# Splitting the experts' up weights into two fp32r parts, with three fp32r products per f32 product

### What does this kernel compute?

```python
xf = jnp.broadcast_to(xn[..., None, :], (B, S, TOP_K, D)).reshape(-1, D)
ids = idx.reshape(-1)
up = moe_linear(xf, ids, w_up)          # row i gets w_up[ids[i]]: 256 -> 2 * 512
u, gate = jnp.split(up, 2, axis=-1)
h = u * jax.nn.silu(gate)
down = moe_linear(h, ids, w_down)       # 512 -> 256
```

### What was edited?

Each expert's up weights are copied on ACT into an fp32r tensor (high part), and DVE subtracts that from the weights in place (low part). ACT copies experts 0 to 2, 3 to 5, and 6 and 7 at three places at the end of phase A. DVE forms the low part of expert 0 in phase A and those of experts 1 to 7 at the start of phase B; PE's first up product waits for all eight. Per tile, ACT's scaled rows are written as fp32r, DVE forms their low part with two instructions of 128x128, and PE makes three fp32r products where it made one f32 product: 12 matmul calls of 512 columns in place of 4. To make room, large tiles of phase A are carved out of the high part's tensor and of two weight tensors that phase C uses.

```diff
+            w_hi = experts.enter_context(nc.sbuf_tensor("w_hi", [P, E * DC * 2 * HID], F32R))
+            w_lo = w_up[:].bitcast(F32R)
...
+            def high(e):
+                act.copy(v["w_hi_v"][:, e, :], v["w_up"][:].rearrange("p (e n) -> p e n", e=E)[:, e, :]).then_inc(
+                    v["high_done"], 1)
+            act.wait_ge(moe_loaded, 16 * 2 * E)
...
+            for e in range(3):
+                high(e)
             consume(fam["turn2"], "x2T", B - 1, S_BANK[0])
...
+            for e in range(3, 6):
+                high(e)
             act.wait_ge(tables_done, 2)
             act.wait_ge(pads_done, 1)
             pad(act, range(E // 2, E))
+            for e in range(6, E):
+                high(e)
 
             act.wait_ge(mixes_done, 1)
             act.activation(gap[:], gap[:], ACT.Exp).then_inc(mixes_done, 1)
...
             positions(B - 2)
+
+            low_weights(dve, v, 0)
             consume(fam["route"], "rt", B - 1, T_BANK[1])
...
+def low_weights(dve, v, e):
+    dve.wait_ge(v["high_done"], e + 1)
+    dve.tensor_tensor(v["w_lo_v"][:, e, :], v["w_up"][:].rearrange("p (e n) -> p e n", e=E)[:, e, :],
+                      v["w_hi_v"][:, e, :].bitcast(F32), ALU.subtract).then_inc(v["low_done"], 1)
...
-            ins.then_inc(xT_taken, 1)
+            ins.then_inc(xT_high, 1)
...
+        def low_x(i, u):
+            dve.wait_ge(xT_high, i + 1)
+            for c in range(DC):
+                ins = dve.scalar_tensor_tensor(out=xgT_lo[:, u, c * P:c * P + P], in0=X_BANK[:, c * P:c * P + P],
+                                               scalar=ns[:, c:c + 1], in1=xgT[:, u, c * P:c * P + P].bitcast(F32),
+                                               op0=ALU.mult, op1=ALU.subtract)
+            ins.then_inc(xT_taken, 1)
+
+        for e in range(1, E):
+            low_weights(dve, v, e)
+        low_x(0, 0)
...
             if exists(i + 1):
                 gated(i + 1, 1 - u)
+            if exists(i + 2):
+                low_x(i + 2, u)
...
-                for c in range(DC):
-                    ins = pe.matmul(o[:], xgT[:, u, c * P:c * P + P],
-                                    w_up[:, bass.ds(e * (DC * 2 * HID) + (c * 2 * HID + half * HID), HID)],
-                                    start=c == 0, stop=c == DC - 1)
+                passes = [(xgT, w_hi[:], c) for c in range(DC)] + [(xgT, w_lo, c) for c in range(DC)] + [
+                    (xgT_lo, w_hi[:], c) for c in range(DC)]
+                for n, (rows, w, c) in enumerate(passes):
+                    ins = pe.matmul(o[:], rows[:, u, c * P:c * P + P],
+                                    w[:, bass.ds(e * (DC * 2 * HID) + (c * 2 * HID + half * HID), HID)],
+                                    start=n == 0, stop=n == len(passes) - 1)
...
         turn_x(0, 0, 0)
+        pe.wait_ge(v["low_done"], E)
         up(0, 0, expert(0))
```

More of the change, by code:

```diff
@@ L23 @@
 from contextlib import ExitStack
+import math
 import numpy as np
@@ L164, in hold, with __init__, take @@
         self.n += 1
+class Carved:
+    def __init__(self, flat):
+        self.flat, self.at = flat, 0
+    def take(self, *dims):
+        n = math.prod(dims)
+        a = self.flat[:, self.at:self.at + n]
+        self.at += n
+        assert self.at <= self.flat.shape[1]
+        if len(dims) == 2:
+            return a.rearrange("p (a b) -> p a b", a=dims[0])
+        return a.rearrange("p (a b c) -> p a b c", a=dims[0], b=dims[1])
 def build(nc, x, ctxT, g_x, g_f, Wq0, bq0, Wk0, bk0, Wv0, bv0, Wo0, bo0, nscale, w_routerT, w_upT, w_downT,
@@ L197, in build @@
         scattered, padded = sem("scattered"), sem("padded")
+        high_done, low_done = sem("w_up_high_done"), sem("w_up_low_done")
         tables_done = sem("tables_done")
@@ L208, in build @@
             w_dn_v = w_dn[:].rearrange("p (e c h) -> p e c h", e=E, c=HC)
+            w_hi = experts.enter_context(nc.sbuf_tensor("w_hi", [P, E * DC * 2 * HID], F32R))
+            w_lo = w_up[:].bitcast(F32R)
+            w_hi_v, w_lo_v = (a.rearrange("p (e n) -> p e n", e=E) for a in (w_hi[:], w_lo))
             phase_a(nc, locals())
@@ L224, in phase_a @@
         sem = lambda name: ctx.enter_context(nc.semaphore(name))
-        wq, wk, wv = (sb(n, [P, DC, D]) for n in ("wq0", "wk0", "wv0"))
-        wo = sb("wo0", [P, 2, D])
+        early = Carved(v["w_hi"][:].bitcast(F32))
+        w1 = v["w"]
+        late, later_ = (Carved(w1[k][:].rearrange("p c n -> p (c n)")) for k in ("wq", "wk"))
+        wq, wk, wv = (early.take(DC, D) for _ in range(3))
+        wo = late.take(2, D)
         bvs = sb("bvs", [P, 2])
@@ L238, in phase_a @@
         rev = sb("rev", [P, TT, E])
[L239 to L246, removed]
+        xn = early.take(TT, D)
+        xnT = early.take(DC, S)
+        cT = early.take(DC, S)
+        kT = early.take(DC, S)
+        qz = early.take(DC, 2, S)
+        V = early.take(TT, NH, SLOT0)
+        prob = early.take(4, 384)
+        pT = early.take(10, 384)
         nmax = sb("nmax0", [P, 2, TT, 2])
@@ L250, in phase_a @@
         rT = sb("rT0", [P, S], F32R)
-        oT = sb("oT0", [P, 2, S])
-        oTn = sb("oTn0", [P, 2, S])
+        oT = late.take(2, S)
+        oTn = late.take(2, S)
         st = sb("st0", [P, TT, 6])
@@ L258, in phase_a @@
         lnw2 = sb("lnw02", [P, 5, TT])
-        xp = sb("xp", [P, TT, D])
-        xs = sb("xs", [P, TT, D])
-        xt = sb("xt0", [P, TT, D])
+        xp = early.take(TT, D)
+        xs = late.take(TT, D)
+        xt = early.take(TT, D)
         one_sel = xs[0:NH, 0, :].rearrange("p (g n) -> p g n", g=2)
@@ L264, in phase_a @@
         bvb = xt[:, 0, :].rearrange("p (g n) -> p g n", g=2)
-        x2T = sb("x2T", [P, DC, S])
+        x2T = later_.take(DC, S)
         lg = sb("lg0", [P, TT, E])
@@ L278, in phase_a @@
         pos4_last = sb("pos4_last", [P, 2 * TT], U32)
-        xp_last = prob[:].rearrange("p g k -> p (g k)")[:, 0:TT * D].rearrange("p (t d) -> p t d", t=TT)
-        xs_last = qz[:].rearrange("p c a s -> p (c a s)")[:, 0:TT * D].rearrange("p (t d) -> p t d", t=TT)
+        xp_last, xs_last = later_.take(TT, D), later_.take(TT, D)
         w_loaded = sem("w_loaded")
@@ L596, in _ @@
             act.copy(oT[:, 1, :], O_BANK[:, 0:S]).then_inc(out_taken, 1)
+            def high(e):
+                act.copy(v["w_hi_v"][:, e, :], v["w_up"][:].rearrange("p (e n) -> p e n", e=E)[:, e, :]).then_inc(
+                    v["high_done"], 1)
+            act.wait_ge(moe_loaded, 16 * 2 * E)
+            act.wait_ge(pT_ready, B * NPAIR * 2)
+            act.wait_ge(pT_last, B * NPAIR)
+            act.wait_ge(xp_used, B)
+            for e in range(3):
+                high(e)
             consume(fam["turn2"], "x2T", B - 1, S_BANK[0])
@@ L1048, in experts_program @@
     xg = sb("xg", [P, 2, D])
-    xgT = sb("xgT", [P, 2, DC * P])
+    xgT, xgT_lo = (sb(n, [P, 2, DC * P], F32R) for n in ("xgT_hi", "xgT_lo"))
+    w_hi, w_lo, xT_high = v["w_hi"], v["w_lo"], sem("moe_xT_high")
     sg = sb("sg", [P, 2, HID])
@@ L1173, in _ @@
         gated(0, 0)
+        low_x(1, 1)
         def slot(i, u, t):
@@ L1986 @@
     from concourse.bass_utils import run_bass_kernel_spmd
-    nc = bacc.Bacc("TRN2", target_bir_lowering=False, num_devices=1)
+    nc = bacc.Bacc("TRN2", target_bir_lowering=False, num_devices=1, dynamic_dma_scratch_size=4096)
     arrays = laid_out(inputs)
```

### What does the profiler show before the change?

How to read it: one execution, slowest core, us unless ns; L and a number is a source line. 1 busy time by engine, 2 the same in 40 slices (tenths; PEclk the granted TensorE clock), 3 DMA queues, 4 the chain that set the end, 5 groups by cost and what they waited for, 6 DMA issues and landing times. The chain is left out here.

```text
span 1166.4 us, 23575 instructions
## 1 busy us (share of the span) xinstructions
PE 1048.4 (90%) x7574; PEld 786.5 (67%) x7575; DVE 677.9 (58%) x1584; ACT 496.6 (43%) x1651; POOL 193.1 (17%) x252
## 2 busy tenths in 40 slices
PE   3699999982999999983899999999999999999887
PEld 2466666661566666652777787887887878878675
DVE  2356777765222222226676776767867778676653
ACT  1477878851222222223543443534435344353312
POOL 4114445533000000006402001011010110000000
PEclk9699999985999999995999999999999999999998
DMA  8800000003211111116000000001000010000000
GB/s 275 293 11 29 27 27 27 28 20 119 80 45 45 45 45 45 45 37 220 6 24 13 17 1 29 9 0 36 0 23 13 0 36 0 9 1 1 10 10 10
DMA packets 38771, 49.84 MB, mean 43 GB/s; under 512 B 6433, under 2 KB 33441, under 8 KB 38721
## 3 DMA queue, kind: packets, MB, share of 16 engines
q1 hardware_dynamic: 33776, 39.75, 10.4%
q0 software_dynamic: 3120, 8.52, 2.2%
q10 hardware_dynamic: 1824, 0.92, 0.3%
HBM read 36.60 MB, written 12.58 MB: 42 GB/s over the span
## 5 line engine op out<-in xcount | busy, mean ns | idle before, releaser
L1518 ACT ACTIVATE prob<-heads_bank,nmax 128x256 f32<-128x256 f32 x256 | 119.9, 477 | 142.0 <-DVE nmax L1762 142.0
L1198 PE MATMUL heads_bank<-w_up,xgT 128*128 x236 | 110.4, 605 | 0.8 <-ACT xgT L1124 0.8
L550 ACT ACTIVATE prob<-heads_bank,nmax 128x128 f32<-128x128 f32 (+1 forms) x256 | 105.1, 438 | 4.1 <-DVE nmax L762 3.1
L1151 DVE TENSOR_TENSOR hh<-heads_bank,sg 128x512 f32<-128x512 f32 x39 | 27.0, 692 | 134.9 <-ACT sg L1130 134.9
L1768 DVE COPY wv<-heads_bank 128x512 f32<-128x512 f32 x128 | 87.6, 684 | 9.5 <-PE heads_bank L1907 8.4
L1762 DVE TENSOR_REDUCE nmax<-heads_bank 128x2 f32<-128x512 f32 x128 | 82.0, 682 | 17.7 <-PE heads_bank L1918 16.4
L1907 PE MATMUL heads_bank<-ident,prob 128*128 128x128 f32 x512 | 84.2, 287 | 2.8 <-DVE wv L1768 2.8
L1907 PEld LDWEIGHTS heads_bank<-ident,prob 128*128 128x128 f32 x512 | 53.9, 141 | 36.5 <-issue 20.0
L1198 PEld LDWEIGHTS heads_bank<-w_up,xgT 128*128 128x128 f32 x236 | 44.2, 194 | 49.7 <-issue 49.7
L1210 PE MATMUL bank<-w_dn,hT 128*128 x312 | 73.9, 380 | 0.9 <-DVE hT L1178 0.9
L1931 PE MATMUL heads_bank<-wv,V 128*64 128x256 f32 x512 | 69.4, 392 | 0.0
(11 more groups left out here) (340 smaller groups left out, 2686.2 us busy)
## 6 DMA issues: line engine op xcount, KB each, us to landing
w_up<-w_upT SPq DMA_DIRECT2D x8, 1024.0 KB, 14.1
xg<-rows_in SPq DMA_DIRECT2D x39, 128.0 KB, 2.0
rows_out<-yy SPq DMA_DIRECT2D x39, 128.0 KB, 1.7
w_dn<-w_downT SPq DMA_DIRECT2D x8, 512.0 KB, 12.3
cT<-ctxT SPq DMA_DIRECT2D x8, 256.0 KB, 2.8
cT_raw<-ctxT SPq DMA_DIRECT2D x8, 256.0 KB, 2.8
out<-ob SPq DMA_DIRECT2D x8, 256.0 KB, 2.1
x_all<-x SPq DMA_DIRECT2D x1, 1792.0 KB, 11.2
```

The source lines that it names most:

```text
L550: return act.activation(prob[:, 2 * (p % 2) + i, c0:c1], S_BANK[2 * (p % 2) + i][:, c0:c1], ACT.Exp, bias=nmax[:, p % 2, t, i:i + 1], accu ...
L1198: ins = pe.matmul(o[:], xgT[:, u, c * P:c * P + P], w_up[:, bass.ds(e * (DC * 2 * HID) + (c * 2 * HID + half * HID), HID)], start=c == 0, ...
L1518: ins = act.activation(prob[:, s % 4, t * S:t * S + S], S_BANK[s % 2][:, t * S:t * S + S], ACT.Exp, bias=nmax[:, s % 4, t:t + 1], accum_ou ...
```

### How long did it take before?

| what | before |
|---|---|
| median of 3 runs | 1164.97 us (1164.9 to 1167.93) |
| the profiled execution: its own time, its span | 1168.23 us, 1166.4 us |
| PE busy | 1048.4 us (90%) |
| DVE busy | 677.9 us (58%) |
| ACT busy | 496.6 us (43%) |
| phase B's first and phase C's first DVE instruction | 284.36 and 524.03 us |
| ACT's last two activations of x2T in phase A | 268.50 to 269.34 us |
| ACT's last instruction of phase A (L607) | 281.32 us, 0.21 us |
| ACT in phase A after the copy of oT (L596) ends | free from 260.72 us |
| the longest of phase A's last DMA issues of ACT (L328) | 276.74 to 280.86 us |
| an ACT copy of 128x2048 f32 into fp32r (L1449) | 1.88 us |

### What was expected?

The prediction took PE to set the pace in the expert loop. From 1165 us it took 28 for shorter products and added 14.3 for the later start and 1.2 for leaks: 1152.5 us, range 1145 to 1162 us.

### What happened to the run time?

Change in run time: -1.1%.

The changed kernel takes 1153.68 us (median of 4 runs, 1150.74 to 1158.46) against 1166.45 us for the kernel before (median of 4, 1164.9 to 1169.01). The ratio is 0.9892, with a 95% interval of 0.9848 to 0.9937. It is faster, by about 12.8 us.

The account below looks back on a forecast made before the run.

Parts of the forecast that it names:

- That PE sets the pace in the loop: Expert loop: PE sets the pace; a tile takes 5.82 us, about 3.44 us of it in eight f32 up instructions.
- Twelve products in 2.7 us, 28 us gained in all: Expert loop: twelve fp32r products at 0.21 to 0.23 us replace 3.44 us, saving 0.72 us for each of 39 tiles.
- Two small DVE instructions per tile: Expert loop: two added DVE instructions, estimated at 0.3 us each, just fit behind PE's transposes.
- The leak of 0.03 us a tile: Expert loop: DVE's small instructions leak at worst 0.1 us a tile, 4 us in all; the sum held 1.2 us.
- A delay of 3.3 us at the end of phase A: End of phase A: ACT's last two copies, 1.88 us each, make phase B start near 287.7 us instead of 284.36.
- The subtraction in phase A falls into a wait: Phase A: DVE's one subtraction there falls into a wait; the sum has no term for it.
- Seven subtractions at the start of phase B: Start of phase B: seven DVE subtractions of 2.28 us, 16 us, put the first up product near 304.3 us, not 289.01.
- About 1 us back in the first tile: First tile of phase B: its products, at a lower clock, are shorter too, taking about 1 us off the 15.3 us delay.
- The strongest way to the slower side: Expert loop: register-addressed fp32r products need 0.3 us each, nothing is won, about 1183 us; slower by over 0.3%: 0.09.
- The sum: Whole kernel: 1165 us, less 28 in the loop, plus 14.3 for the later start and 1.2 for leaks, gives 1152.5 us.

### Why was the prediction right?

**The cause.** The kernel is 12.8 us faster because an f32 product of 512 columns occupied PE for 0.86 us (3.44 us for four), and the three fp32r products in its place occupy it for 0.70 us (twelve matmuls at 0.23 us). A tile fell from 5.82 to 5.15 us, and the stretch from the first up product to the last tile's copy from 232.60 to 206.87 us, 25.7 us less. Against that stands a phase B whose first up product comes 12.0 us later, and 0.95 us at the end of phase A. With all copies and subtractions kept but one f32 product made, the kernel took 1180.0 us and its tile 5.82 us, so the gain in the loop is PE's alone. With DVE's seven subtractions at the start of phase B left out it took 1144.0 us, with the first up product 11.1 us earlier, so they are most of the price of 12.95 us. Another 0.9 us are small DVE instructions ahead of the first tile's product, and the 0.95 us in phase A come over POOL.

The Trainium skill says in "FP8 and Floating Point Precision", section "TensorE Precision Notes", that a true FP32 product makes four passes through the array, of high and low parts with each other. The traces come near that: 0.86 us is 3.7 times, and not four times, the 0.23 us of one fp32r matmul of the same size.

**That PE sets the pace in the loop: right.** The gain per tile, 0.67 us, is the shortening of PE's own work. With only two of the three products the tile fell further, to 4.24 us, and the kernel took 1116.8 us, so PE was still the limit.

**Twelve products in 2.7 us, 28 us gained in all: the mechanism right, the term too large.** The pace was 0.23 us, the upper end of the 0.21 to 0.23 that had been read. Twelve take 2.8 us and not 2.7, a tile gave 0.67 us and not 0.72, and the 39 tiles gave 25.7 us, with what the slow first tile gave among them.

**Two small DVE instructions per tile, of 0.3 us each, for the low part of the rows, that just fit behind PE's transposes: right.** They measured 0.60 us for the two and ended 0.18 us before the next up product, behind PE's transposes. The leak of 0.03 us a tile that the sum held was not there: in the kernel with f32 products and these instructions the tile took the same 5.82 us as before. That miss of 1.2 us makes up part of the one on the size of the gain.

**A delay of 3.3 us at the end of phase A, because ACT's last two copies of weights hold it back: wrong in its path.** From the last copy of the attention's `oT` to the start of phase B it was 0.95 us more than before. ACT's last activation did come 2.5 us later, counted from that copy, but nothing waited for it: ACT was through with phase A at 280.8 us, and POOL, whose end releases phase B, at 281.7 us. In the kernel before, too, POOL was last, at 284.1 us.

**The subtraction in phase A falls into a wait, at no cost: wrong.** It holds POOL up by 2.0 us. While DVE made that subtraction of 2.29 us, a POOL instruction of 0.20 us took 2.20 us, and POOL's last scatters of rows started 2.0 us later. In the kernel with the new layout alone, which has no subtraction, it took 0.20 us. On the other side POOL's end came 1.4 us sooner behind its last scatter, 1.2 us of which the layout alone gives. The +0.95 us is what is left of the two, and of 0.3 us that the later scatters lose. Without the subtraction ACT with its copies would have been the last to end, by the two ends above about 1.0 us sooner; that is an estimate, and no run tried it. That the sum, with 3.3 us for a path that did not bind, missed this stage by 2.35 us and no more is luck.

**Seven subtractions at the start of phase B, and the first up product 12 us later counted from that start: right.** The prediction's 304.3 - 287.7 = 16.6 us from phase B's start to the first up product is the 16.64 us measured. Its parts fit less well. The seven took 15.5 us, not 16, as each begins about 0.09 us before the end of the one ahead. The low part of the first rows ended 0.53 us later, and PE started 0.61 us after that, where it started 0.15 us after it in the kernel without the seven subtractions. PE reads the tile's expert number only behind its wait for the weights, which may be the reason; that was not tried. The Trainium skill has, in "VectorE: DVE Perf Modes", section "The TRN2 errata", (N + 151) / 0.96 ns for an fp32 `tensor_tensor` add, which for 2048 elements is 2291 ns; the eight subtractions of this trace agree, with 2283 to 2295 ns.

**About 1 us back in the first tile, whose products run at a lower clock: right, at 0.8 us.** Its up product took 6.1 us before (289.01 to the transposes at 295.1) and 5.3 us after.

**The strongest way to the slower side, a fp32r matmul with an address from a register only every 0.3 us: it did not occur.** PE's queue ran four address instructions of 46 ns (median, 42 to 65) and four of 32 ns per tile, 156 of each in all, and the matmuls still started 0.23 us apart. The prediction's 1183 us for this case do not follow from its terms: 12 x 0.3 - 3.44 = 0.16 us a tile is 6 us in the loop, and with 14.3 us at the start that is 1186 us.

**The sum.** -28 + 14.3 + 1.2 = -12.5 us was forecast; -25.7 + 12.0 + 0.95 = -12.8 us was measured. That the total is closer than its terms is luck. Loop, leak and first tile together were put at -28 + 1.2 - 1 = -27.8 us and gave -25.7; the two delays were put at 3.3 + 12 = 15.3 us and cost 12.95. The two misses, of 2.1 and 2.35 us, cancel. Beside the later 13 runs of the kernel before, with a median of 1164.42 us, the measured difference would be -10.7 us.

### What carries over to other kernels?

Where an engine's queue is full from one tile to the next, the gain of a shorter instruction is the difference of paces, read from start to start and not from modelled durations, times the number of tiles; the price of preparing data must be read at the place where its first user waits. For work put in front of the end of a phase, look first for the engine that ends last (here POOL, and not ACT with its copies), and for what each new instruction does to its neighbours: a subtraction that cost DVE nothing held POOL up by 2.0 us. A one-time preparation that every tile needs only in part (here eight weight blocks, awaited all at once) costs its length less what the engine had idle there: 11 of 15.5 us. Split the stages between fixed marks of both traces before explaining a total, since stages that the change does not touch differed by 4 us between two single executions.

### What did the runs show of the hardware?

Three things that I had not expected. The first is POOL's: a `tensor_tensor` of 128x2 that takes 0.20 us took 2.20 us, in each of the four kernels in which DVE was making an f32 subtraction of 128x2048 at that time, and ended within 0.1 us of it. The second is the scatter of phase A. The stretch from the span's start to the same `oT` copy took 254.46, 257.02, 257.04, 257.87, 260.09 and 260.35 us in six profiled executions whose order of work is nearly the same up to there, and the kernels with 254.46 us and 260.35 us take the same time in the median. The granted clock has a part in it: from 245 us to that copy it was 1.00 in the executions with 254.46 and 257.87 us and 0.78 to 0.86 in the other four. Beyond that, those with 254.46, 257.02 and 257.04 us are 3.1 to 3.4 us ahead of the other three, for which no cause was found. The third is PE's clock at the start of phase B. It was 0.50, the lower level of 1.2 GHz, from 266 us on, after PE had been busy for 1.7 of the 6 us ahead of that, and stayed there while PE stood idle in front of its first up product. The windows view of the kernel after, from the start of phase B to the first up product, and from there to the last `yy` copy (busy us and instructions of PE, PE's loads, DVE, ACT and POOL, then the granted clock, the share of the DMA and GB/s):

```profile
282.00:298.64 16.64, 0.66 (x2) 0.30 (x3) 16.60 (x14) 1.91 (x3) 0.00 (x0) 0.50 0.56 167
298.64:505.51 206.87, 204.37 (x1012) 170.96 (x1012) 75.81 (x165) 57.49 (x154) 0.00 (x0) 0.99 0.15 47
```

The first tile's up products still ran at 0.50, one pair every 0.86 us; in the second tile, at 1.00, it was 0.46 us. In the kernel before, PE had also stood idle ahead of its first up product, and that tile's up products took 6.1 us where later ones took 3.44, at a granted clock of 0.58: the slow first tile was there already.
